# Spreading combine weights through DRAM, and keeping h and kv in PSUM, in a macaron transformer block

### What is the reference?

```python
def ffn(x):                                  # MoE, 16 experts of 64, top 2, and a shared expert of 352
    shared = silu(x @ shared_w_gate.T) * (x @ shared_w_up.T) @ shared_w_down.T
    shared = shared * sigmoid(x @ shared_gate_w.T)
    probs = softmax(x @ gate_w.T)
    rw, sel = top_k(probs, 2)
    rw = rw / rw.sum(-1)                     # combine: rw at sel, 0 elsewhere
    g, h = split(einsum('nd,edf->nef', x, w_gate_up))
    return einsum('nef,efd,ne->nd', silu(g) * h, w_down, combine) + shared

def attn(X):                                 # 16 heads of 8
    KV = einsum('blhd,blhe->blhde', K, V)    # K, V, Q = X @ Wk.T, X @ Wv.T, X @ Wq.T
    Y = einsum('blhd,blhde->blhe', Q, cumsum(KV, axis=1))
    Y = einsum('hed,blhd->blhe', Bm, Y)      # Bm from Ltri
    return Y @ Wc.T

x = x + 0.5 * ffn(layernorm(x))
x = x + attn(layernorm(x))
x = x + 0.5 * ffn(layernorm(x))
```

### What was edited?

- The matmuls that spread the combine weights, the constant that they use, and ScalarE's copies of their result are gone. The transposed weights of the 16 experts are written to a DRAM tensor (`rows`), and eight DMAs read them back, each row to 64 partitions, into `cx`.
- The shared expert's gate comes from three matmuls with its weight column repeated 128 times (`share`), and two ScalarE operations. The shared blocks now come first in each FFN.
- Up-projections have three PSUM banks instead of two; h is written over the up-projection in its bank, and hh and hl are read from there. kv is written over v in its bank; cum reads it there, and the next v waits for cum.
- Combine weights are no longer split into halves.

```diff
+ROW = [(b + EXPERT) % BLOCKS for b in range(BLOCKS)]
+UP_BANKS = 3
...
-    9: [("f2.pick", -1), ("f2.weigh", -1)],
-    10: [("f2.comb", -1), ("f1.norm", 1)],
+    9: [("f2.pick", -1), ("f2.weigh", -1), ("f2.share", -1)],
+    10: [("f2.comb", -1), ("f1.norm", 1), ("f2.spread", -1)],
...
-    18: [("at.q", 0), ("at.qT", 0), ("at.v0", 0)],
-    19: [("at.v1", 0), ("f1.keep", 1), ("f1.comb", 1), ("f1.combT", 1)],
+    18: [("at.q", 0), ("at.qT", 0), ("at.v0", 0), ("f1.share", 1)],
+    19: [("at.v1", 0), ("f1.keep", 1), ("f1.comb", 1), ("f1.combT", 1), ("f1.spread", 1)],
...
+                    sp.dma_start(rows, cT[0:NE, :]).then_inc(s_rows, 16)
+                    sp.wait_ge(s_rows, 16 * before + 16)
+                    for k in range(PAIRS):
+                        if not first(s, u):
+                            sp.wait_ge(s_sc, before * BLOCKS - 2 * (PAIRS - 1 - k))
+                        for half in range(2):
+                            row = rows.rearrange("(b h) t -> h b t", h=2)[half, 2 * k:2 * k + 2, :]
+                            sp.dma_start(cx[ROWS[half], 2 * k:2 * k + 2, :],
+                                         row.unsqueeze(0).to_broadcast([P // 2, 2, TOK])).then_inc(s_cx[k], 16)
...
-                pool.wait_ge(s_cs, spread_of(s, u, b) + 1)
+                if b == 0:
+                    pool.wait_ge(s_sh[s], u + 1)
+                elif b >= SHARED and (b - SHARED) % 2 == 0:
+                    pool.wait_ge(s_cx[(b - SHARED) // 2], 32 * ffns_before(s, u) + 32)
+                weight = share[s][0:w, :] if b < SHARED else cx[0:w, b - SHARED]
...
+                    nc.scalar.activation(share[s][:], pt[:], ACT.Tanh, scale=0.5).then_inc(s_sht[s], 1)
+                    act.wait_ge(s_sht[s], u + 1)
+                    nc.scalar.activation(share[s][:], share[s][:], ACT.Copy, bias=1.0).then_inc(s_sh[s], 1)
...
-                    if b < SPREAD:
-                        act.wait_ge(s_c, spread_of(s, u, b) + 1)
-                        nc.scalar.activation(spread_in(b), pc[:], ACT.Copy).then_inc(s_cs, 1)
...
-                    nc.scalar.activation(hh[0:w, b % BUFS], h32[0:w, b % BUFS], ACT.Copy).then_inc(s_hh, 1)
+                    nc.scalar.activation(hh[0:w, b % BUFS], pu[bank][0:w, :], ACT.Copy).then_inc(s_hh, 1)
...
-                    nc.vector.tensor_tensor(kv[:, e % 2], pv[:], kT[:], ALU.mult).then_inc(s_kv, 1)
+                    nc.vector.tensor_tensor(pv[:], pv[:], kT[:], ALU.mult).then_inc(s_kv, 1)
...
-                    nc.vector.tensor_tensor_scan(cum[:, e % AT_BUFS], ones[:].to_broadcast([P, TOK]), kv[:, e % 2],
+                    nc.vector.tensor_tensor_scan(cum[:, e % AT_BUFS], ones[:].to_broadcast([P, TOK]), pv[:],
                                                  0.0, ALU.mult, ALU.add).then_inc(s_cum, 1)
...
-                    nc.vector.tensor_tensor(hl[0:w, b % BUFS], h32[0:w, b % BUFS],
+                    nc.vector.tensor_tensor(hl[0:w, b % BUFS], pu[bank][0:w, :],
                                             hh[0:w, b % BUFS].bitcast(F32), ALU.subtract).then_inc(s_hlo, 1)
...
-                    nc.vector.tensor_tensor(h32[0:w, b % BUFS], pu[par][0:w, :], sc[0:w, b % BUFS],
+                    nc.vector.tensor_tensor(pu[bank][0:w, :], pu[bank][0:w, :], sc[0:w, b % BUFS],
                                             ALU.mult).then_inc(s_h, 1)
...
-                    nc.vector.tensor_copy(ch[s][:, :, 0:NE + 1], cb[s][:]).then_inc(s_hl[s], 1)
-                    dve.wait_ge(s_hl[s], 2 * u + 1)
-                    nc.vector.tensor_tensor(ch[s][:, :, LO:LO + NE + 1], cb[s][:],
-                                            ch[s][:, :, 0:NE + 1].bitcast(F32), ALU.subtract).then_inc(s_hl[s], 1)
...
+            def shared(s):
+                def f(u, i, steady):
+                    pe.wait_ge(s_xl[s], u + 1)
...
+                    bank(i, steady, f"{s}.share")
+                    h, l = (x[buffers(s, u)][:] for x in (xh, xl))
+                    three(pt[:], ws_h[:], ws_l[:], h, l).then_inc(s_shp[s], 1)
...
-                    pe.wait_ge(s_kv, u * HD + e)
+                    pe.wait_ge(s_cum, u * HD + e)
...
-                nc.tensor.matmul(pc[:], sel[:, b * P:(b + 1) * P], cT[buffers(s, u)][:], start=True,
-                                 stop=True).then_inc(s_c, 1)
...
-                if not isinstance(n, int) or n >= 2:
-                    pe.wait_ge(s_h, n - 1)
+                before = 2 if b < 2 else 5 if b == 2 else UP_BANKS
+                if not isinstance(n, int) or n >= before:
+                    pe.wait_ge(s_hlo, n - before + 1)
```

More of the change, by code:

```diff
@@ L43 @@
 BLOCKS = -(-HID // P)
-WIDTH = [min(P, HID - P * b) for b in range(BLOCKS)]
 FULL = HID // P
-SPREAD = NE * FF // P + 1
+EXPERT = NE * FF // P
+SHARED = BLOCKS - EXPERT
+ROW = [(b + EXPERT) % BLOCKS for b in range(BLOCKS)]
+WIDTH = [min(P, HID - P * row) for row in ROW]
+TAIL = HID - P * FULL
+PAIRS = EXPERT // 2
 RW = NE + 2
-LW = RW + 6
+LW = NE + 6
 LOWEST = -3.0e38
@@ L51 @@
 EPS = 1e-5
-LO = 64
 SLOTS = 2 * BLOCKS
@@ L60 @@
 ROWS = (slice(0, P // 2), slice(P // 2, P))
-C_ID, C_HM, C_SEL = 0, P, 2 * P
-C_REP = C_SEL + SPREAD * P
+C_ID, C_HM, C_REP = 0, P, 2 * P
 C_N = C_REP + HALF_E * P
@@ L132 @@
 }
-BANK_USES = ("turn", "unturn", "logits", "comb", "k", "q")
+BANK_USES = ("turn", "unturn", "logits", "share", "comb", "k", "q")
 def places(i, steady):
@@ L154, in bank_uses @@
     if not steady and i == -1:
-        return [("f1.turn", 0), ("f1.logits", 0), ("f1.comb", 0)]
+        return [("f1.turn", 0), ("f1.logits", 0), ("f1.share", 0), ("f1.comb", 0)]
     at = places(i, steady)
@@ L202, in block_of @@
     n = ffns_before(stage, unit) * BLOCKS + b
-    return stage, unit, b, n, WIDTH[b], (n if isinstance(n, int) else b + (stage == "f1")) % 2
+    return stage, unit, b, n, WIDTH[b], b % UP_BANKS
 def macaron(nc, x, wg, wu, wd, rw, wq, wk, wv, wc, lt, const, out):
@@ L260, in macaron @@
         gone = {s: sb(f"gone_{s}", [P, NT, LW]) for s in ffns}
[L261 to L267, removed]
+        th = {s: sb(f"th_{s}", [P, NT, NE]) for s in ffns}
+        picked = {s: sb(f"picked_{s}", [P, NT, NE]) for s in ffns}
+        ch = {s: sb(f"ch_{s}", [P, NT, P]) for s in ffns}
+        cT = sb("cT", [P, TOK])
+        share = {s: sb(f"share_{s}", [P, TOK]) for s in ffns}
+        cx = sb("cx", [P, EXPERT, TOK])
+        sg, sc = (sb(n, [P, BUFS, TOK]) for n in ("sg", "sc"))
         hh, hl = (sb(n, [P, BUFS, TOK], F32R) for n in ("hh", "hl"))
@@ L271, in macaron @@
         vhl = sb("vhl", [P, 2, TOK], F32R)
-        kv = sb("kv", [P, 2, TOK])
         cum, prod = (sb(n, [P, AT_BUFS, TOK]) for n in ("cum", "prod"))
-        pg, pc, py, pv, pa, pt = (pb(n) for n in ("pg", "pc", "py", "pv", "pa", "pt"))
-        pu = [pb("pu0"), pb("pu1")]
+        pg, py, pv, pa, pt = (pb(n) for n in ("pg", "py", "pv", "pa", "pt"))
+        pu = [pb(f"pu{k}") for k in range(UP_BANKS)]
+        rows = nc.dram_tensor("rows", [NE, TOK], F32).ap()
         s_x, s_out, s_idt, s_cst, s_atw = (sem(n) for n in ("x_in", "out_done", "identity_in", "cst_in", "atw_in"))
         s_unused = sem("table_loaded")
-        s_gpc, s_sel, s_rep = sem("pool_consts"), sem("sel_ready"), sem("rep_ready")
-        split = ("rw", "wg", "wu", "wd", "wq", "wk", "wv")
+        s_gpc, s_rep = sem("pool_consts"), sem("rep_ready")
+        split = ("rw", "wg", "wu", "wd", "ws", "wq", "wk", "wv")
         s_win = {w: sem(f"{w}_in") for w in split[:4]}
@@ L288, in macaron @@
             "low_done", "bm_ready", "bmix_done", "mixin_done", "mx_ready", "mix_done"))
-        s_g, s_sg, s_u, s_c, s_cs, s_sc, s_h, s_hh, s_hlo, s_d = (sem(n) for n in (
-            "gate_ready", "silu_done", "up_ready", "spread_ready", "spread_done", "scaled_done",
-            "h_done", "h_hi", "h_lo", "down_done"))
+        s_g, s_sg, s_u, s_sc, s_h, s_hh, s_hlo, s_d = (sem(n) for n in (
+            "gate_ready", "silu_done", "up_ready", "scaled_done", "h_done", "h_hi", "h_lo", "down_done"))
+        s_rows = sem("rows_out")
+        s_cx = [sem(f"weights_in{k}") for k in range(PAIRS)]
+        s_shp = {s: sem(f"{s}_share_ready") for s in ("f1", "f2")}
+        s_sht = {s: sem(f"{s}_share_tanh") for s in ("f1", "f2")}
+        s_sh = {s: sem(f"{s}_share_done") for s in ("f1", "f2")}
         s_st6 = {s: sem(f"{s}_stats6") for s in stages}
@@ L303, in macaron @@
         s_agg = sem("aggregate")
-        s_hl = {s: sem(f"{s}_halves") for s in ffns}
         s_th = {s: sem(f"{s}_tanh") for s in ffns}
         s_cbp = {s: sem(f"{s}_comb_turned") for s in ffns}
-        s_cT = {s: sem(f"{s}_comb_ready") for s in ffns}
+        s_cT = sem("comb_ready")
         s_y = {s: sem(f"{s}_yT") for s in stages}
@@ L391, in stage_input, with first @@
             return x_next if s == "f1" else xs[residual(s, u)]
-        def spread_in(b):
-            return cs[:, b % BUFS] if b < SPREAD - 1 else cs_shared[:]
         def input_used(s, u):
```

(130 more changed lines are left out.)

41 lines of the change are left out of this document (18 added, 23 removed), and 3 rows, old and new, of the table MOVED.

### What does the profiler show before the change?

One profiled execution on the slowest core, in us unless ns is written; L12 is line 12 of the kernel. 1 busy time (PEld: TensorE's weight loads), 2 busy tenths in 40 slices (PEclk: granted clock), 3 DMA queues, 4 the chain that ended last, 5 costly groups with the idle time before them and its releaser, 6 DMA issues.

```text
span 684.9 us, 8990 instructions
## 1 busy us (share of the span) xinstructions
PE 590.3 (86%) x2394; PEld 418.1 (61%) x2394; DVE 577.1 (84%) x1160; ACT 348.5 (51%) x649; POOL 375.9 (55%) x305
## 2 busy tenths in 40 slices
PE   2799778998989879988999879988899888976896
PEld 1576316765667657865677656765577656732674
DVE  4686887799889998899889998899889987886774
ACT  2666303664457435664467435754466434620473
POOL 5454253557745766556645766556645754624453
PEclk9999876999999999999999999999999999988998
DMA  6000000000000000000000000000000000000000
GB/s 212 15 2 0 17 0 0 1 16 1 15 1 2 16 16 0 1 16 0 15 0 0 15 15 0 0 15 0 15 0 0 1 16 2 0 1 0 0 17 15
DMA packets 11325, 7.90 MB, mean 12 GB/s; under 512 B 704, under 2 KB 10912, under 8 KB 11296
## 3 DMA queue, kind: packets, MB, share of 16 engines
q1 hardware_dynamic: 10864, 6.79, 3.2%
q10 hardware_dynamic: 432, 0.78, 0.3%
HBM read 5.47 MB, written 2.10 MB: 11 GB/s over the span
## 4 chain that ended last, share of the span: by engine, by line
DVE 31%; PE 24%; issue 20%; POOL 14%; ACT 5%; POOLq 1%; DVEq 0%; ACTq 0%
POOL sc L482 8%; DVE cum L772 6%; DVE hl L781 6%; DVE h L790 5%; DVE kv L768 3%; POOL prod L465 3%; PE py L982 3%; DVE xn_f L676 3%; DVE xn_at L676 2%; PE pg L858 2%; PE pg L859 2%; PE pg L860 2%; PE py L984 2%; PE py L983 2%; PE pt L885 2%
## 5 line engine op out<-in xcount | busy, mean ns | idle before, releaser
L482 POOL TENSOR_TENSOR sc<-sg,cs 128x512 f32<-128x512 f32 x128 | 170.9, 1336 | 132.7 <-ACT cs L576 122.2
L781 DVE TENSOR_TENSOR hl<-h,hh 128x512 fp32r<-128x512 f32 (+1 forms) x176 | 147.9, 840 | 32.1 <-ACT hh L585 31.5
L585 ACT ACTIVATE hh<-h 128x512 fp32r<-128x512 f32 (+1 forms) x176 | 111.0, 631 | 121.2 <-DVE h L790 120.3
L573 ACT ACTIVATE sg<-pg 128x512 f32<-128x512 f32 (+1 forms) x176 | 104.8, 595 | 93.7 <-PE pg L860 92.6
L465 POOL TENSOR_TENSOR prod<-cum,qT 128x512 f32<-128x512 f32 x64 | 96.3, 1505 | 90.7 <-DVE cum L772 77.8
L790 DVE TENSOR_TENSOR h<-pu,sc 128x512 f32<-128x512 f32 (+1 forms) x176 | 119.6, 679 | 8.1 <-POOL sc L482 8.0
L772 DVE TENSOR_TENSOR_SCAN cum<-ones,kv 128x512 f32<-128x512 f32 x64 | 119.5, 1867 | 4.7
L982 PE MATMUL py<-hh,wd_h 128*128 128x512 f32 (+1 forms) x176 | 86.3, 490 | 23.9 <-DVE hl L781 23.9
L482 POOL TENSOR_TENSOR sc<-sg,cs_shared 128x512 f32<-128x512 f32 (+1 forms) x48 | 66.0, 1376 | 59.4 <-ACT sg L573 35.8
L962 PE MATMUL pa<-prod,mix 128*128 128x512 f32 x128 | 72.0, 654 | 15.9 <-POOL prod L465 15.9
L576 ACT ACTIVATE cs<-pc 128x512 f32<-128x512 f32 x128 | 75.9, 593 | 0.6 <-PE pc L1007 0.6
(11 more groups left out here) (146 smaller groups left out, 918.1 us busy)
## 6 DMA issues: line engine op xcount, KB each, us to landing
x_next<-in_x SPq DMA_DIRECT2D x8, 256.0 KB, 2.8
out<-x_out SPq DMA_DIRECT2D x8, 256.0 KB, 2.3
cst<-in_const SPq DMA_DIRECT2D x1, 896.0 KB, 8.3
wg_s<-in_wg SPq DMA_DIRECT2D x1, 688.0 KB, 4.7
wu_s<-in_wu ACTq DMA_DIRECT2D x1, 688.0 KB, 8.2
wd_s<-in_wd SPq DMA_DIRECT2D x1, 640.0 KB, 9.6
cst<-in_const ACTq DMA_DIRECT2D x1, 64.0 KB, 2.6
wq_s<-in_wq SPq DMA_DIRECT2D x1, 64.0 KB, 5.4
```

What stands on the lines that cost most here:

```text
L482: nc.gpsimd.tensor_tensor(sc[0:w, b % BUFS], sg[0:w, b % BUFS], spread_in(b)[0:w], ALU.mult).then_inc(s_sc, 1)
L573: nc.scalar.activation(sg[0:w, b % BUFS], pg[0:w, :], ACT.Silu).then_inc(s_sg, 1)
L585: nc.scalar.activation(hh[0:w, b % BUFS], h32[0:w, b % BUFS], ACT.Copy).then_inc(s_hh, 1)
L781: nc.vector.tensor_tensor(hl[0:w, b % BUFS], h32[0:w, b % BUFS], hh[0:w, b % BUFS].bitcast(F32), ALU.subtract).then_inc(s_hlo, 1)
```

### What were the times without the change?

| | before |
|---|---|
| median of 3 runs | 682.05 us (680.91 to 683.65) |
| profiled execution, its own time | 686.72 us |
| its span | 684.9 us |
| TensorE matmul busy | 590.3 us (86%) |
| VectorE busy | 577.1 us (84%) |
| GpSimd busy | 375.9 us (55%) |
| ScalarE busy | 348.5 us (51%) |
| mean granted TensorE clock | 0.967 |
| DMA moved | 7.90 MB |

### What did the forecast say?

VectorE was taken to set the pace in the attention slots, then TensorE. 5 to 6 us a unit, 40 to 48 us for eight units, less some 5 for new waits, gave 642 us, 8 in 10 between 624 and 666.

### What happened to the run time?

Change in run time: -3.5%.

| | before | after |
|---|---|---|
| median, all runs of the comparison | 682.85 us (680.91 to 684.21) | 658.48 us (657.94 to 658.91) |
| ratio | | 0.9645, 95% interval 0.9618 to 0.9672 |
| profiled execution, its own time | 686.72 us | 657.94 us |
| its span | 684.9 us | 656.0 us |
| TensorE matmul busy | 590.3 us | 562.5 us |

The change is 24.4 us faster. VectorE lost 70.5 us of work and ScalarE 55.9 us, so most of what was taken off them did not become time.

What follows compares the result with a forecast made beforehand.

Steps and rivals of the forecast that it cites:

- The step on hl and cum: On VectorE, cum falls from a mean of 1.867 to 1.22 us (41 us less), hl from 0.832 to 0.68 (25 less).
- The step on the attention slots: Eight attention slots a unit fall from 4.1 us to some 3.6, where TensorE takes over: 3 to 4 us.
- less some 5 for new waits: Some 5 us taken off the gain: v waits for cum instead of kv, two of eleven up-projections wait for hl.
- The step on TensorE's work: TensorE loses 33 us of spread matmuls, gains 11 for the shared gate: 2.8 us a unit, about 2 of it counting.
- The step on ScalarE: ScalarE loses the cs copies, so GpSimd's sc starts about 0.6 us earlier in a block.
- The other waits: New waits forecast within the 5 us: two of eleven up-projections wait for hl, and v waits for cum.
- The feared DRAM round trip: Strongest way to slower: transfers some 2 us late in 16 FFNs, v's wait eats attention gain: 705 us; slower 0.08.

### Why was the prediction right in direction and too large in size?

The forecast was 642 us, by way of a VectorE that sets the pace in the attention slots and would be freed there; 658.5 us were measured, 24.4 us less instead of 41. A slot here is one of the 22 steps of a loop iteration, one FFN block each; a unit is one sequence, which takes 76.8 us in the kernel before and 73.7 after.

**The main cause.** VectorE's running sum cum no longer waits for GpSimd in SBUF. Writing kv (v times k) over v in its PSUM bank, so that cum reads it there, done alone in the kernel before, brings it from 685.4 to 657.1 us, which is as much as the whole change brings. cum falls from a mean of 1.867 to 1.221 us, and six slots of a unit with attention work (of eight, all but the first two) from 28.9 to 24.0 us. With one operand in PSUM cum took 1.22 us even beside a GpSimd operation; with both in SBUF it took 2.15 us there. In the kernel before, each cum over 1.5 us took 1.22 us and what was left of the GpSimd operation when it began, less some 0.14 us. The Trainium skill, page "SBUF — State Buffer", section "Who interferes with whom", states that a VectorE instruction with two SBUF inputs contends with a GpSimd instruction that reads SBUF, and that one with at most one SBUF input, outside VectorE's two-port modes, does not. The trace agrees, with 1.22 against 2.15 us.

**The step on hl and cum** (both lose their excess) was right in the durations, 0.679 and 1.220 us against 0.68 and 1.22 forecast, but their worth doesn't add up. h is the product that hl, its low half, is made from; the change keeps h in PSUM as well. With both h and kv back in SBUF the changed kernel took 694.2 us, with h alone back 666.7, with kv alone back 662.8, with neither 658.5. Either move gives about 30 us, and the second 4 to 8 more. The two act in different places:

- kv's move, with h in SBUF, takes 4.6 us a unit out of those six attention slots (27.4 to 22.8 us). VectorE's four operations there (hl, h, kv, cum) add up by each kernel's means to 3.98 us with both in SBUF and 3.38 with kv in PSUM, while the shortest attention slots take 3.2 us.
- h's move, with kv in SBUF, takes only 1.4 us out of the same slots (27.4 to 26.0 us; VectorE's sum is 3.67 us) and 2.9 out of the rest of a unit. With h in SBUF TensorE waits longer there (for ScalarE's copy of q alone 18.6 us against 11.6 in total), and its granted clock is lower, 0.97 against 0.99 from 125 to 560 us.
- As second moves both meet the waits that they bring. When kv moves second, TensorE's wait for hl ahead of the up-projection falls from 22.1 to 13.4 us in total and that for GpSimd's prod from 12.3 to 0.7, while v's wait rises from 5.6 (for kv) to 21.7 us (for cum), and the granted clock falls from 0.99 to 0.98; 4.3 us are gained. When h moves second, the attention slots get 1.6 us a unit longer, as up waits for hl, and the others 3.3 shorter, where the clock rises from 0.96 to 0.98; 8.2 us are gained.

**The step on the attention slots** (eight of them, from 4.1 us to some 3.6, where TensorE takes over: 3 to 4 us a unit) was right in kind and off in its parts. The slots were unequal, 3.2 to 6.6 us by their means before. The 3.6 us counted ten matmuls besides v's; without the spread there are nine, and the shortest slots took 3.2 us. Six of the eight slots gained 4.5 us a unit, more than forecast; with the other two, one of which holds the new wait of the next step, all eight gained some 1.5.

**The step that failed: "less some 5 for new waits".** The largest new wait wasn't in the sum. The shared gate's three matmuls were put behind q's in the same PSUM bank, in the first attention slot (slot 18), and TensorE, which keeps its order, stood up to 1.92 us until ScalarE had copied q out. That slot went from 3.4 to 6.2 us a unit, some 22 us in eight units (an estimate), and in some units TensorE's clock fell behind the wait (granted clock 0.66 from 364 to 368 us, matmuls 0.43 us apart instead of 0.23). With these matmuls three slots earlier, and nothing else altered, the kernel took 645.4 us, 13.1 us less: most of the 16.5 us by which the forecast was off.

**The step on TensorE's work** (2.8 us a unit less, about 2 of it gained) was too large as well. With all 144 spread matmuls put back, 33 us of work, the kernel lost only 5.9 us. 11 us of the 33 went into TensorE's wait for the normalized input of the second FFN, 23.4 us in the changed kernel and 12.3 with the matmuls back, and 3.5 us into that for attention's (4.8 and 1.3 us). Some 8 us more were lost to the clock (an estimate from its means, 0.959 of a span of 656.0 us against 0.971 of 661.9 us with the matmuls back). About 5 us stay unplaced.

**The step on ScalarE** (without its copies GpSimd's product sc starts about 0.6 us earlier) held: sc began a median of 0.70 us after silu's end before, and 0.08 us after the change. The sum had no term for it.

**The other waits.** Those of up for hl were forecast in kind, and reached 13.4 us in total. v's wait for cum rose to 21.7 us in total from 15.4 us for kv, which is mild. The feared DRAM round trip cost nothing: in all 16 FFNs each transfer of the weights landed at least 1.7 us before the first multiplication that reads it, by the landing times of the trace. Some waits of GpSimd's multiplications by these weights have no visible releaser (37.6 us in all, none of them from 240 to 540 us); it was not the transfers, and they stay unexplained.

**Taken together.** Of the change, the move of kv alone is enough for the gain, but it is not the only way to it: all of the change without it took 662.8 us, 22.6 less than the kernel before. On top of kv's move the rest (weights through DRAM, shared gate apart, h in its bank) nets to nothing as placed: 657.1 us without it and 658.5 us with it, with overlapping intervals of the ratio. It is worth some 11 to 12 us once the shared gate's wait is gone (645.4 us). That the time fell inside the stated range is in part luck: the waits and TensorE's work were misjudged to one side, six of the attention slots to the other.

### What carries over to other kernels?

Add up each engine's operations in one slot of the loop, not over the span: relief of one engine is worth something only until the next engine's sum, or a wait that the relief itself brings, is reached. Two moves that were each worth about 30 us alone were worth 35.7 together here. Before a difference is put down to the work that was moved, compare the granted clock of TensorE in the two loops: putting h back in SBUF cost 8.2 us with the same idle time of TensorE, at a clock of 0.96 instead of 0.98. If VectorE operations come in two durations, put the longer of them beside GpSimd's timeline; an operand left in PSUM took the slow case away here. A small operation added to a shared PSUM bank should be placed where the bank's former user is long done, since an engine that keeps its order stalls whole at it.

### What did the runs show of the hardware that had not been expected?

- What VectorE's cum waits out is exact enough to count with: in the kernel before, the 50 cum over 1.5 us each took 1.22 us plus the rest of the running GpSimd operation, less 0.13 to 0.15 us.
- The contention costs GpSimd too, through hl far more than through cum: prod took 1.505 us before and 1.281 us after, 1.464 with h in SBUF and kv in PSUM, and 1.280 with kv in SBUF and h in PSUM. In the kernel before, all 42 prod over 1.4 us began while a hl ran that read both inputs from SBUF. sc took 1.336 us before and 1.288 us after.
- A VectorE multiplication written over its own PSUM input took 0.689 to 0.697 us, against 0.671 to 0.680 us into SBUF: 0.01 to 0.03 us more.
- Eight transfers of 256 KB, queued behind one another right after a 32 KB store to DRAM, landed in a median of 5.3 us each, against 2.2 us for the output store of the same size. The load of the next input took 5.3 us instead of 2.8. 33.5 MB more moved without one of the weights' transfers landing late.
